# Layer 2 gated delta recurrence: tokens on the rows in place of block-diagonal factors, gated output by units of four sequences

**Profile.** One profiled execution on the slowest core, in us unless ns is written; L12 is line 12 of the kernel. 1 busy time (PEld: TensorE's weight loads), 2 busy tenths in 40 slices (PEclk: granted clock), 3 DMA queues, 4 the chain that ended last, 5 costly groups with the idle time before them and its releaser, 6 DMA issues. The chain is left out here.

```text
span 3012.0 us, 41331 instructions
## 1 busy us (share of the span) xinstructions
PE 2132.0 (71%) x13954; PEld 1302.5 (43%) x13973; DVE 1692.0 (56%) x4286; ACT 1190.8 (40%) x1934; POOL 1106.1 (37%) x1519
## 2 busy tenths in 40 slices
PE   3856362639984999758808975259458889679999
PEld 3430031424442677635508953157324444234444
DVE  5999756246636333358764433643256677455555
ACT  2759230117662133335404544003115556434444
POOL 4758410032211356464060001033353430157676
PEclk9985575759996999967655555559759999789999
DMA  3542110212211055511021000013242321043330
GB/s 82 136 114 84 39 46 3 62 29 35 40 16 34 17 178 181 147 34 32 11 72 16 0 2 0 2 61 99 60 62 50 50 37 22 1 102 62 60 63 11
DMA packets 141663, 161.83 MB, mean 54 GB/s; under 512 B 51018, under 2 KB 111212, under 8 KB 139164
## 3 DMA queue, kind: packets, MB, share of 16 engines
q1 hardware_dynamic: 116636, 113.60, 16.8%
q0 software_dynamic: 14656, 43.15, 5.3%
q10 hardware_dynamic: 10176, 2.62, 0.6%
HBM read 105.70 MB, written 32.97 MB: 46 GB/s over the span
## 5 line engine op out<-in xcount | busy, mean ns | idle before, releaser
L1452 ACT ACTIVATE l3a_pT<-l3a_ps_s 128x1024 f32<-128x1024 f32 x160 | 163.2, 1025 | 119.9 <-PE l3a_ps_s L1338 119.6
L983 ACT ACTIVATE l1a_pT<-l1a_ps_s 128x1024 f32<-128x1024 f32 x160 | 161.6, 1024 | 69.0 <-PE l1a_ps_s L898 67.8
L1324 PE MATMUL l3a_ps_m<-l3a_kT,l3a_qT 57*128 57x384 bf16 (+3 forms) x512 | 130.3, 324 | 64.6 <-DMA l3a_qT<-l3a_mT 25.6
L673 POOL TENSOR_TENSOR l3f_act<-l3f_act,l3f_wb 128x512 f32<-128x512 f32 x128 | 172.2, 1345 | 10.2
L613 ACT ACTIVATE l3f_up<-l3f_ps_u,l3f_b 128x512 f32<-128x512 f32 x128 | 88.0, 687 | 212.9 <-PE l3f_ps_u L564 212.9
L631 DVE TENSOR_SCALAR l3f_gate<-l3f_ps_g,l3f_b 128x512 f32<-128x512 f32 x128 | 96.1, 750 | 126.3 <-PE l3f_ps_g L561 125.9
L561 PE MATMUL l3f_ps_g<-xT,l3f_w 128*128 128x512 f32 x256 | 131.8, 596 | 11.5 <-DMA l3f_wb<-l3f_rows_dram 11.5
L574 PE MATMUL l3f_ps_y<-l3f_act,l3f_w 128*128 128x512 f32 x256 | 131.4, 596 | 0.8 <-POOL l3f_act L673 0.7
L564 PE MATMUL l3f_ps_u<-xT,l3f_w 128*128 128x512 f32 x256 | 131.4, 595 | 0.0
L3846 DVE SCALAR_TENSOR_TENSOR l1f_act<-l1f_ps_u,l1f_w,l1f_gate 128x256 f32<-128x256 f32 x132 | 63.9, 484 | 119.6 <-ACT l1f_gate L3824 119.6
L663 POOL TENSOR_SCALAR l3f_up<-l3f_up 128x512 f32<-128x512 f32 x128 | 78.8, 615 | 131.1 <-ACT l3f_up L613 129.4
(11 more groups left out here) (762 smaller groups left out, 6023.3 us busy)
## 6 DMA issues: line engine op xcount, KB each, us to landing
l3f_wb<-l3f_rows_dram SPq DMA_DIRECT2D x7, 2048.0 KB, 15.2
l0s_x_dram<-l0s_part SPq DMA_DIRECT2D x16, 384.0 KB, 2.6
l2f_w<-L_w SPq DMA_DIRECT2D x8, 768.0 KB, 4.8
l3a_kT<-l3a_part SPq DMA_DIRECT2D x96, 64.0 KB
table_y<-l1f_y SPq DMA_DIRECT2D x44, 128.0 KB, 1.8
l1a_qT<-l1a_q_turned SPq DMA_DIRECT2D x84, 64.0 KB
l3a_qT<-l3a_part SPq DMA_DIRECT2D x84, 64.0 KB
l0f_spread<-l0f_rows_dram SPq DMA_DIRECT2D x8, 512.0 KB
```

What stands on the lines that cost most here:

```text
L673: pool.tensor_tensor(act_out[:, s % RING, :], act_out[:, s % RING, :], wb[:, b % 2, e, :], ALU.mult)\
L983: act.activation(pT[:, g % 2, u, :, :], ps_s[:, n % 2, :, :], ACT.Exp, scale=SCALE)\
L1324: pe.matmul(ps_m[:, par, at:at + w], qT6[rows(par, k), i, p, t * P:(t + 1) * P], kT6[rows(par, k), i, p, 0:w], start=(at, p) == items[0][0 ...
L1452: act.activation(pT[:, g % 2, u, :, :], ps_s[:, n % 2, :, :], ACT.Exp, scale=SCALE)\
```

**Timings so far.**

| | before |
|---|---|
| median of 3 runs (lowest to highest) | 3011.72 us (3008.2 to 3016.22) |
| the profiled execution: its time, its span | 3013.74 us, 3012.0 us |
| mean granted clock of PE | 0.788 |
| busy share of PE, PEld, DVE, ACT, POOL | 71%, 43%, 56%, 40%, 37% |

**Computes.**

```python
def step(state, inp):                      # lax.scan over the tokens
    qt, kt, vt, at, bt, ot = inp
    old = jnp.einsum('bhvk,bhk->bhv', state, kt)
    erase = jnp.einsum('bhv,bhk->bhvk', old, kt)
    write = jnp.einsum('bhv,bhk->bhvk', vt, kt)
    state = a4 * (state - b4 * erase) + b4 * write     # a4, b4: at, bt per head
    read = jnp.einsum('bhvk,bhk->bhv', state, qt)
    read = _rmsnorm(read).reshape(B, D)    # over the 32 values of a head
    out = ot * (read @ W_out + b_out) * ramp
    return (state, out)
```

**Modification.**

`chunk_products` makes three operands per sequence in the layout [channels, part, chunk, 32] (it transposes v*beta as well) and writes them to DRAM; `invert_chunks` reads them back with tokens on the rows, four sequences above each other. In `chunk_recurrence` the loops are unrolled, the operands are read in place, and each chunk has 88 products: 8 of 128 rows into 32 rows, twice; 32 of 32x32, twice; and 8 of 32 rows into 128. ACT copies and squares the output of a chunk, DVE sums the squares by head. `gated_output` works on 8 units, each a quarter of the tokens of four sequences, with two buffers of each kind; the norm is applied by POOL, token by row.

```diff
@@ chunk_products
@@ SP
-                sp.wait_ge(l_saved, b * 64 + 64)
+                sp.wait_ge(S["all_read"], b + 1)
+                for n in range(3):
+                    for h in range(RHEADS):
+                        at = n * P + 32 * h
+                        sp.dma_start(store.akv_dram[b, :, :, at:at + 32].rearrange("c s k -> s c k"),
+                                     akv[32 * h:32 * h + 32, b % 2, n, :, :]).then_inc(akv_saved[b % 2], 16)
+            sp.wait_ge(l_saved, BATCH * 64)
+            for i in range(2):
+                sp.wait_ge(akv_saved[i], 16 * 12 * (BATCH // 2))
@@ DVE
+                if b >= 2:
+                    dve.wait_ge(akv_saved[u], 16 * 12 * (b // 2))
+                dve.drain()
+                dve.transpose(akv[:, u, VB, :, :].rearrange("p c k -> p (c k)"), vb[:, :])
@@ invert_chunks, SP
+            for b in range(BATCH):
+                rows = slice(32 * (b % 4), 32 * (b % 4) + 32)
+                sp.dma_start(store.akv[rows, b // 4, :, :], store.akv_dram[b].rearrange("c s k -> s c k"))\
+                  .then_inc(operands_loaded, 16)
@@ chunk_recurrence (new), loads on SP
+            for i in range(CHUNKS // PART):          # PART = 4 chunks
+                for b in seqs:
+                    for h in range(RHEADS):
+                        eng.dma_start(t_all[row4(b % 4), b // 4, PART * i:PART * i + PART, h, :],
+                                      t_dram[b, h, PART * i:PART * i + PART].rearrange("c s t -> s c t")).then_inc(t_loaded[i], 16)
@@ chunk_recurrence (new), PE
+                for b in range(BATCH):
+                    g, i = b // 4, b % 4
+                    last = pe.matmul(ps[row4(i), BANK_A, g * P:(g + 1) * P], store.kq[:, c, b, 0:32], sdiag[:, b, :],
+                                     start=True, stop=True)
+                last.then_inc(S["a_ready"], 1)
...
+                for b in range(BATCH):
+                    g, i = b // 4, b % 4
+                    pe.matmul(ps[row4(i), BANK_O + g, 0:P], store.kq[:, c, b, 32:64], sdiag[:, b, :],
+                              start=True, stop=False, skip_group_check=True)
...
+                pe.wait_ge(S["x_ready"], c + 1)
+                for g in range(2):
+                    for h in range(RHEADS):
+                        for i in range(4):
+                            last = pe.matmul(ps[row4(i), BANK_U, g * P + 32 * h:g * P + 32 * h + 32],
+                                             t_all[row4(i), g, c, h, :], x[row4(i), g, 32 * h:32 * h + 32],
+                                             start=True, stop=True)
+                last.then_inc(S["solved"], 1)
+                pe.wait_ge(S["u_ready"], c + 1)
+                if c < CHUNKS - 1:
+                    for g in range(2):
+                        for i in range(4):
+                            last = pe.matmul(ps[:, BANK_C + i, g * P:(g + 1) * P], of(KD, c)[row4(i), g, :], u[row4(i), g, :],
+                                             start=True, stop=True)
+                    last.then_inc(S["c_ready"], 1)
+                for g in range(2):
+                    for h in range(RHEADS):
+                        for i in range(4):
+                            cols = slice(32 * h, 32 * h + 32)
+                            last = pe.matmul(ps[row4(i), BANK_O + g, cols], of(AQ, c)[row4(i), g, cols], u[row4(i), g, cols],
+                                             start=False, stop=True, skip_group_check=True)
+                last.then_inc(S["o_ready"], 1)
@@ chunk_recurrence (new), DVE
+                dve.wait_ge(S["a_ready"], c + 1)
+                dve.tensor_tensor(x[:, :, :], of(VB, c), pairs(ps[:, BANK_A, 0:2 * P]), ALU.subtract)\
+                   .then_inc(S["x_ready"], 1)
+                if c:
+                    sum_squares(c - 1)
+                dve.wait_ge(S["solved"], c + 1)
+                dve.tensor_copy(u[:, :, :], pairs(ps[:, BANK_U, 0:2 * P])).then_inc(S["u_ready"], 1)
+                if c < CHUNKS - 1:
+                    dve.wait_ge(S["c_ready"], c + 1)
...
+                    for h in range(RHEADS):
...
+                        last = dve.tensor_tensor(by_bank(sdiag[rows, :, cols]), by_bank(scaled[rows, :, :]), added, ALU.add)
+                    last.then_inc(S["state_ready"], 1)
@@ gated_output (new), PE: 8 units
+            def turn_o(n):
+                pe.wait_ge(S["normed"], n + 1)
...
+                for c in range(PART):
+                    last = pe.transpose(ps_o[:, n % 2, c * P:(c + 1) * P], on[:, n % 2, c * P:(c + 1) * P], core.ident[:, :])
...
+            def multiply(n):
+                pe.wait_ge(S["o_copied"], n + 1)
...
+                pe.matmul(ps_y[:, n % 2, :], w_out[:, :], onT[:, n % 2, :], start=True, stop=True).then_inc(S["y_ready"], 1)
...
+            def turn_y(n):
+                pe.wait_ge(S["gated"], n + 1)
...
+                for i in range(HB):
+                    last = pe.transpose(ps_t[:, n % 2, i * P:(i + 1) * P], y[:, n % 2, i * P:(i + 1) * P], core.ident[:, :])
```

More of the change, by code:

```diff
@@ L2644, in chunk_products @@
         "k_read", "kdiag_a", "kdiag_v", "prod_ready", "l_ready", "all_read")}
+    AQ, KD, VB = range(3)
+    akv_saved = [core.sem(f"{name}_akv_saved{i}") for i in range(2)]
     l_saved = core.sem(name + "_l_saved")
@@ L2953, in operands_of @@
                 dve.tensor_copy(store.last[:, :, b:b + 1], chunks(gam[:, :])[:, :, CHUNK - 1:CHUNK])
-                dve.tensor_tensor(store.ak[:, :, b, 32:64], chunks(ktok[:, :]),
+                dve.tensor_tensor(akv[:, u, KD, :, :], chunks(ktok[:, :]),
                                   chunks(dec[:, :])[:, :, CHUNK - 1:CHUNK].to_broadcast([P, CHUNKS, CHUNK]), ALU.mult)
@@ L2960, in operands_of @@
                 dve.tensor_tensor(l_sb[:, :, :], prod[:, :, 0:32], chunks(dec_b[:, :]), ALU.mult).then_inc(S["l_ready"], 1)
-                dve.tensor_tensor(store.ak[:, :, b, 0:32], prod[:, :, 32:64], chunks(dec[:, :]), ALU.mult)\
+                dve.tensor_tensor(akv[:, u, AQ, :, :], prod[:, :, 32:64], chunks(dec[:, :]), ALU.mult)\
                    .then_inc(S["all_read"], 1)
@@ L2976, in _, with invert_chunks @@
                 operands_of(b)
-def invert_chunks(core, name, l_dram, t_dram):
+def invert_chunks(core, name, store, t_dram):
     nc = core.nc
     SYS, MINE = 4, 3
-    loaded, started, done, saved = (core.sem(f"{name}_{n}") for n in ("loaded", "started", "done", "saved"))
+    loaded, started, done, saved, operands_loaded = (core.sem(f"{name}_{n}") for n in (
+        "loaded", "started", "done", "saved", "operands_loaded"))
     with ExitStack() as ctx:
@@ L3026, in _, with chunk_recurrence @@
             rows_off(dve, 0, MINE, lambda n, size: outer[:, :].rearrange("p (s k) -> p s k", s=MINE)[:, :, 0:size])
-def chunk_recurrence(core, name, store, t_dram, o_all):
+def chunk_recurrence(core, name, store, t_dram, o_all, squares):
     nc = core.nc
-    HB = BATCH // 2
+    HB, PART = BATCH // 2, CHUNKS // 4
     S = {n: core.sem(f"{name}_{n}") for n in (
-        "loaded", "const_ready", "operands", "step_done", "s_ready", "so_ready", "x_ready", "o1_done", "u_ready", "u_diag_a", "u_diag_v",
-        "c_ready", "s_turned", "s_diag_a", "s_diag_v")}
+        "const_ready", "a_ready", "x_ready", "solved", "u_ready", "c_ready", "state_ready", "scaled_ready",
+        "o_ready", "o_copied", "o_squared", "summed")}
+    t_loaded = [core.sem(f"{name}_t_loaded{i}") for i in range(CHUNKS // PART)]
+    AQ, KD, VB = range(3)
@@ L3046, in chunk_recurrence @@
-        ps_a = core.ps(name + "_ps_a", [P, 2, 512], ctx=ctx)
-        ps_u = core.ps(name + "_ps_u", [P, 2, 512], ctx=ctx)
-        ps_c = core.ps(name + "_ps_c", [P, 2, 512], ctx=ctx)
-        block = ctx.enter_context(nc.Block())
[L3050 to L3057, removed]
+        t_all = sb("t_all", [P, 2, CHUNKS, RHEADS, CHUNK])
@@ new lines, in chunk_recurrence @@
+        sdiag, scaled = sb("sdiag", [P, BATCH, P]), sb("scaled", [P, BATCH, RD])
+        x, u, sq = sb("x", [P, 2, P]), sb("u", [P, 2, P]), sb("sq", [P, 2, P])
+        ps = core.ps(name + "_ps", [P, 8, 512], ctx=ctx)
+        block = ctx.enter_context(nc.Block())
+        of = lambda n, c: store.akv[:, :, c, n * P:(n + 1) * P]
+        row4 = lambda i: slice(32 * i, 32 * i + 32)
+        pairs = lambda a: a.rearrange("p (g k) -> p g k", g=2)
+        BANK_A, BANK_U, BANK_C, BANK_O = 0, 1, 2, 6
@@ L3059, in _, with load @@
+        def load(eng, seqs):
+            for i in range(CHUNKS // PART):
[3 more added lines that the diff above has]
+                                      t_dram[b, h, PART * i:PART * i + PART].rearrange("c s t -> s c t")).then_inc(t_loaded[i], 16)
         @block.sync
         def _(sp):
-            load(sp, (0, 1))
+            load(sp, range(BATCH))
         @block.gpsimd
@@ L3065, in _ @@
             pool.memset(sdiag[:, :, :], 0.0)
-            pool.memset(udiag[:, :, :], 0.0)
-            pool.memset(tdiag[:, :, :, :], 0.0)
-            pool.memset(state[:, :, :], 0.0)
```

(240 more changed lines are left out.)

76 lines of the change are left out of this document (9 added, 67 removed).

**Effect.** The kernel now needs 4.0% less time.

| | before | after |
|---|---|---|
| median (lowest to highest), 4 runs each | 3011.59 us (3008.2 to 3016.22) | 2892.07 us (2891.17 to 2893.73) |
| ratio, 95% interval | | 0.9603 (0.9586 to 0.9619) |
| span of the profiled execution | 3012.0 us | 2889.9 us |
| mean granted clock of PE | 0.788 | 0.802 |

A forecast was written before the change was run, and what follows sets the result against it. It summed layer 2's stages as serial, with PE bounding the recurrence and the new gated output pipeline: 3012 - 21 (recurrence) - 50 (gated output) + 10 (costs) = about 2951 us, range 2918 to 2990.

The forecast's parts named there:

- The wide group: Recurrence rates: 256 instructions of 128 columns into 32 took 13.6 us, 53 ns each; estimated 0.1 us at half clock.
- The small group: Recurrence rates: 512 small instructions took 10.6 us, 21 ns each; estimated 0.035 to 0.04 us at half clock.
- 9 us for a chunk: Recurrence: 10.5 us a chunk without overlap, about 9 us as PE blocks overlap at their ends; 21 us saved in all.
- the four additions: Recurrence: additions on DVE, forecast to be hidden by each chunk's last product of 2.4 us.
- the shorter wait at the start: Before the first chunk: block diagonals need not be filled, saving about 2 us.
- a pipeline bound by PE: Gated output: about 4 us a unit, 8 units and 12 us of start and end, some 45 us, saving 50.
- the 4 us: Gated output, PE time a unit: 2.07 us of product and two transpositions of 1 us.
- Costs: Extra DVE transposition (0.7 us, 8 times, mostly exposed) and 12 more saves (6 us), less about 2 us: together +10 us.
- The way to slower: Recurrence: array parts do not overlap, a chunk takes 20 us, the kernel about 3130 us; chance of slower 0.05.

**Why the prediction was right in its direction and wrong in its size.**

The prediction said faster, and named the right stages: the recurrence, whose products on 32-row and 32-column parts of the array overlap, and the gated output, which becomes a pipeline. It forecast 2951 us; the kernel took 2892.07 us, against 3011.59 us before.

**The main cause.** Two stages gave the 119.5 us: in the traces the recurrence went from 182.4 to 118.2 us, and the gated output from 98.5 to 28.7 us, while the operands' way through DRAM cost 10 us. With the gated output of before put back alone, the kernel took 2959.09 us, so that stage is worth 67.0 us of the total. It gains because units overlap, with the higher clock that came with it: with one unit at a time the kernel took 2935.72 us. What makes the recurrence faster is that PE works on four parts of its array at once, a part being a strip of 32 rows or columns. When all products of a part followed each other, blocks of 64 small instructions took 3.06 in place of 1.08 us, and the kernel 2941.08 us. When the wide products lay on one part as well, a block of 16 took 3.62 in place of 1.08 us at the same granted clock, a chunk 13.2 us on average, and the recurrence 224.5 us: more than before the change, with the same count and shapes of products as after it. The Trainium skill, TensorEngine Tiling (Array Packing), section Key Properties, says that "Different tiles can execute LdWeights and Matmul in parallel", and its section Theoretical Speedup puts this at up to four times for a dimension of 32; the trace agrees, with 3.62 over 1.08 us for a wide block, its start and end included.

**Recurrence: the mechanism held, the rates were mis-sized.** The step took the rate of such products from the averages of two groups of other layers, 53 ns for 128 columns into 32 and 21 ns for small ones, and nearly doubled them because those layers ran at the full clock. In the changed kernel, at the granted clock of 0.50, a block of 16 wide instructions starts 0.85 us after the last (53 ns an instruction, where 100 were forecast), and 64 small ones take 1.08 us in all (17 ns each, where 35 to 40 were forecast). The two averages misled in different ways. The wide group came in blocks of 8, and 13.6 us over its 32 blocks are 0.43 us a block, of which the last instruction's own duration is 0.27 us: that is paid once in a block and not per instruction. The small group came in long blocks, but its products were larger: 64 rows and 64 streamed columns, where the new ones have 32 of each. Lines of the kernel before, at a granted clock of 1.00, show a block of the small group, and a block of 16 with the shape of the new wide ones:

```profile
65.33 2.95 PE L2069 MATMUL l0a_ps<-ident,l0a_qT 64*32 64x64 f32 x144 [0.52 <-ACT l0a_qT L2193]
...
91.55 0.64 PE L2101 MATMUL l0a_ps<-l0s_phi,l0s_vaug 128*32 128x128 f32 x16
```

An instruction of the block of 16 lasts 273 ns, so one starts every (0.64 - 0.27) / 15 = 25 ns. In the changed kernel it lasts 421 ns at 0.50, and one starts every (1.08 - 0.42) / 15 = 44 ns. Doubling for the clock was therefore about right, and the 53 ns that were doubled were about twice too many. In the block of 144 one starts every 19 ns at 1.00; the new small instructions last 236 ns and start every 13 ns at 0.50. How much of that is the smaller shape was not taken apart. The forecast thus had 9 us for a chunk, and the chunk took 6.56 us, although PE's waits for DVE took 1.37 us in place of 0.8: at 1.08 us the last product no longer hides the four additions, which take 1.71 us. The shorter chunks and the shorter wait at the start make 64 us where 23 were forecast.

**Gated output: right in kind, too cautious in size.** The step took a pipeline bound by PE at 4 us a unit, 45 us in all. The start and the end took 12 us as forecast (8.0 us to the first operation of DVE on a unit, 4.2 us from the last unit's on). The term that failed is the 4 us, because it left the clock at the half level. While the clock was near that level (0.54 on average) PE was indeed the limit, busy for 3.95 of 4 us. The clock rose to 1.00 once units overlapped; the product then took 1.02 us and the two transpositions 0.66 and 0.60 us, 2.3 us in all, and DVE became the limit at 2.1 to 2.9 us a unit, 2.4 us on average: 28.7 us in all. With one unit at a time the clock stayed at 0.50, a unit was a chain of 8.6 us, and the kernel took 2935.72 us, so the overlap and the clock that came with it are worth 43.7 us. How much of these is the clock's was not taken apart.

**Costs: right in sum.** 12 us were forecast for one more DVE transposition a sequence and twelve more saves behind the last. The stage ended 9.6 us later. The saves were the larger part (6.5 us), as this line of the timeline after the change shows. The stage's first product had begun 1.7 us later too, so the eight transpositions of 0.71 us were mostly hidden, where the forecast had them mostly exposed:

```profile
1510.31 6.54 SPq L2692 DMA_DIRECT2D l2a_akv_dram<-l2p_akv  x12
```

**The way to slower** was parts that do not overlap, at 20 us a chunk and 3130 us in all; its own terms (48 times 0.22 us, 128 times 0.055 us, and 0.8 us of exchanges) give 18.4 us. With the products of a part in a row and the wide ones on one part, a chunk took 13.2 us and the kernel 2989.54 us. The price of a wide instruction at the half clock was right (3.62 us for 16); the small blocks never took more than 3.1 us, and the clock rose within the chunks.

**What to carry to other kernels.**

Small matmuls on parts of the array reach their rate here when the part changes often in PE's queue: every second product was enough for the wide ones, and eight in a row cost both kinds a factor of three. Let the part be the innermost loop. A rate for such products is read from start to start in one long block of the same shape at the clock in question, not from the busy time of a group of short blocks or of larger products. A serial chain over four engines is worth an overlap first: two buffers and a queue order of n, n-1, n-2 gave more here than taking steps out of the chain.

**What the runs showed of the hardware that was not expected.**

- Two products in a row on one part of the array cost a wide block almost nothing (1.10 against 1.08 us for 16 instructions), all eight on one part tripled it (3.62 us); for small products, eight in a row tripled the block too (3.06 against 1.08 us).
- PE was busy for all of the 48 us from 1592 to 1640 in the kernel before, and the granted clock stayed at 0.50. With the wide products on one part it was busy for 47 of 49 us and the clock was 0.64 on average, with 1.00 in some blocks. The time for which PE is busy thus does not tell the two stretches apart; what does was not settled. The window of each, first in the kernel before, then with the wide products on one part (window, its us, busy us of PE, PEld, DVE, ACT, POOL, granted clock, DMA share, GB/s):

```profile
1592.00:1640.00 48.00, 48.00 (x226) 48.00 (x225) 22.97 (x90) 25.71 (x73) 0.00 (x0) 0.50 0.00 0
...
1601.00:1650.00 49.00, 46.93 (x605) 42.53 (x603) 8.95 (x22) 1.97 (x6) 7.29 (x12) 0.64 0.22 34
```

- The gate's multiplication on DVE took 0.69 us alone and up to 1.54 us while POOL multiplied the next unit. The timeline after the change:

```profile
1714.75 0.69 DVE L3273 TENSOR_TENSOR l2g_y<-l2g_y,l2a_og 128x512 f32<-128x512 f32 x1
1715.05 1.30 POOL L3211 TENSOR_TENSOR l2g_on<-xT,l2g_r 128x512 f32<-128x512 f32 x1 [1.78 <-PE l2g_ps_o L3223]
...
1716.78 1.05 POOL L3211 TENSOR_TENSOR l2g_on<-xT,l2g_r 128x512 f32<-128x512 f32 x1 [0.43 <-PE l2g_ps_o L3223]
1716.83 1.54 DVE L3273 TENSOR_TENSOR l2g_y<-l2g_y,l2a_og 128x512 f32<-128x512 f32 x1
...
1724.68 0.69 DVE L3273 TENSOR_TENSOR l2g_y<-l2g_y,l2a_og 128x512 f32<-128x512 f32 x1
```

Where DVE had started first it took 0.69 us, and POOL 1.30 us in place of 1.05. With one unit at a time, where POOL is idle at that moment, all eight took 0.69 us. The Trainium skill, GPSIMD Engine Reference, section Specifications, gives the SBUF interfaces of GpSimd as shared with VectorE, with contention where a DVE instruction has two SBUF inputs. The trace agrees: this instruction has two, and took 0.85 us more beside POOL's.
